# Local transformer layers on eight cores: the row maximum subtracted in PSUM by a matmul, the norm spread without a diagonal, and a new order of calls on every compute engine

## The chip, the cores and the metric

The kernel runs on 8 cores of one Trainium2 chip as one program. The time is device microseconds of the slowest core, and one execution was profiled. Engines are called TensorE (PE in the rows, PEld for its weight loads), VectorE (DVE), ScalarE (ACT), GpSimd (POOL) and SyncE (SP).

## The reference, cut to what matters

Four sublayers follow one another: an attention, a local transformer of six layers, a second attention and a quantised MLP. The change lies only in the second, on 1024 tokens of 128 channels per sequence:

```python
for i in range(6):
    x = attn_layer(shift_tokens(x), Wqkv[i], q_scale[i], k_scale[i], Wo[i]) + x
    x = ffn_layer(shift_tokens(x), ln_g[i], ln_b[i], W1[i], b1[i], W2[i], b2[i]) + x
# attn_layer: 16 heads of 64; q and k are divided by their norms, scaled and rotated
sim = einsum('bhwie,bhwje->bhwij', bq, bk2) * 8.0     # windows of 32 look at 64 keys
sim = where(mask, -finfo.max, sim)
attn = softmax(sim, -1)
out = einsum('bhwij,bhwje->bhwie', attn, bv2)
# ffn_layer
mu = x.mean(-1, keepdims=True)
var = ((x - mu) ** 2).mean(-1, keepdims=True)
xn = (x - mu) / sqrt(var + 1e-05) * g + bln
hg = xn @ W1 + b1                                     # 2 x 341 columns
a, gate = split(hg, 2, -1)
return a * gelu(gate) @ W2 + b2
```

## The kernel before, in words

`local_layers` cuts each layer's 1024 tokens into 8 tiles of 128 (`NT`), so that six layers give 48 tiles (`TILES`). It is a software pipeline: `steps(body)` calls `body(n, ...)` for each step n on each engine's instruction stream, and every engine works through its stream in order. Within one step the tile n is projected and normalised (`on(0)`), tile n-1 is transposed and scored, tile n-2 is mixed, and tile n-3 goes through the output projection. MLP chunks are two tiles wide. In an even step from 4 on, `norm_chunk` is set and the mean and variance of a chunk are made; in the odd step after it, `mlp_chunk` is set and the rest of the norm and the MLP run. These are called even and odd steps below. The order of the calls at the end of each `body` is fixed in the code, and semaphores carry the data dependences.

The path of tile n: TensorE makes six column chunks (`project`, lines 1188 to 1190, three matmuls each). ScalarE reads chunks 0 to 3 twice, as `raw` and as squares `sq` (`read_chunk`, L1363 and L1365). VectorE sums the squares (`sum_squares`, L1587) and guards the sum (`guard`, L1595). GpSimd raises it to the power -1/2 (`inverse_norms`, L1507), and VectorE multiplies (`normalise`, L1602). Side 0 is the queries and side 1 the keys. The rotary embedding then takes `rotate_cosine` on GpSimd (L1513), `rotate_sine` in two halves on VectorE (L1613), and an addition (GpSimd L1529 for queries, `rotate_keys` L1623 on VectorE). GpSimd also makes the table `tab_g` (L1498) and, for 30 tiles, the low part of the next layer's weights `w_lo` (L1536) from the high part that ScalarE makes (`high_weights`, L1380).

Scores are accumulated in `pS` on top of a BF16 mask (L1263, L1267). `less_maximum` on VectorE takes the row maximum (L1660) and writes scores less maximum to `sub` (L1663); `exponentials` on ScalarE reads `sub` (L1427). `denominators` (L1630), the transposes `weight_rows`, the copies `copy_weights`, `mix` (L1247), `scale_mixed` (L1650), `mixed_rows`, `out_project` (L1231) and `close_attention` (L1572) follow. In the norm, `ve` is made on VectorE (L1673), `rs` on GpSimd by a power (L1524), a diagonal of `rs` on VectorE (L1678, two operations a chunk into `rs_diag`), which TensorE multiplies by ones (L1301), and `ln` on VectorE (L1685). `offset` on ScalarE makes `xn` (L1452), and `mlp(t)` follows.

Of the kernel before, what the change touches and what calls it, by code (L numbers as in the profile page):

```python
# [1038 lines left out]
def local_layers(nc, d, W, XR, XA, XF, ident, ones, ones_mean, v_dram):  # L1039
# [3 lines left out]
    with ExitStack() as ctx:  # L1043
# [33 lines left out]
        rs_diag = fsq  # L1077
# [18 lines left out]
        sc_ready, mx_ready, sub_ready, ex_ready, dn_ready, dinv_ready = (  # L1096
            sem(n) for n in ("sc_r", "mx_r", "sub_r", "ex_r", "dn_r", "dinv_r"))
# [3 lines left out]
        f_mean, f_sq, f_var, f_ve, f_rs, f_diag, f_spread, f_ln, f_xn, f_ag, f_gate, f_hid, f_out, f_added = (  # L1101
            sem(f"f_{n}") for n in ("mean", "sq", "var", "ve", "rs", "diag", "spread", "ln", "xn", "ag", "gate", "hid", "out", "added"))
# [69 lines left out]
        def _(pe):  # L1172
            pe.wait_ge(first_zero, 2)

            def body(n, on, norm_chunk, mlp_chunk):
# [172 lines left out]

        @block.scalar
        def _(act):  # L1350
            act.wait_ge(zeros_set, 2)

            def body(n, on, norm_chunk, mlp_chunk):
# [65 lines left out]
                def exponentials(f):  # L1419

                    if not on(1):
                        return
# [52 lines left out]
                high_weights()
                copy_mixed()
                gates(2)
                exponentials(0)
                read_chunk(5)
                exponentials(1)  # L1480
# [3 lines left out]
        def _(pool):  # L1484
# [55 lines left out]
        def _(dve):  # L1540
# [37 lines left out]
            def body(n, on, norm_chunk, mlp_chunk):  # L1578
# [626 lines left out]
```

## Time and profile before

| what | value |
|---|---|
| runs of the kernel before | 1829.05, 1816.51 and 1818.85 us, median 1818.85 |
| profiled execution, span of its slowest core | 1816.4 us |
| spans of the 8 cores in it | 1797.7 to 1816.4 us |
| VectorE busy | 1414.5 us, 78% |
| TensorE busy | 1401.6 us, 77% |
| ScalarE busy | 926.8 us, 51% |
| GpSimd busy | 851.0 us, 47% |

The span runs from the first to the last instruction of a core; the page gives no time of the profiled execution beside its span. Its span lies 2.45 us under the median of the runs. Busy shares average over all four sublayers; the local transformer is roughly the stretch from 368 to 1560 us.

### The profile page before, as it was taken

The numbers are of one execution on the slowest core, as the hardware profiler recorded it, in microseconds if no ns is written. First come the engines' busy times: TensorE is split into PE (matmuls) and PEld (weight loads), VectorE is DVE, ScalarE is ACT, GpSimd is POOL, SyncE is SP. The second block draws the span as 40 slices with busy tenths as digits, with TensorE's granted clock in tenths as the row PEclk, the third lists the DMA queues.
The fourth block names the chain that finished last, engine by engine and source line by source line (L and its number), as shares of the span: only waits on it lengthen the run. The fifth ranks groups of instructions, "written<-read, shape, count | busy, mean of one in ns | idle before, by whom it ended". The sixth has DMA issues, their size and how long they took to land. (4 is left out here: it accounts for less than half of the span.)

```text
span 1816.4 us, 32244 instructions; the slowest of 8 cores (1797.7 to 1816.4 us)
## 1 busy us (share of the span) xinstructions
PE 1401.6 (77%) x12045; PEld 895.8 (49%) x12045; DVE 1414.5 (78%) x2006; ACT 926.8 (51%) x1583; POOL 851.0 (47%) x479
## 2 busy tenths in 40 slices
PE   6398999757787778877788778777788888648964
PEld 4022222235566666666666666666666666412432
DVE  3476866279999999999999999999999998326625
ACT  3034655435556566665665666556566665211532
POOL 0133330267666666656666666576656655000001
PEclk8557989878989899988998998999999998765985
DMA  1320000233333334323433333333433223110000
GB/s 41 99 58 13 2 2 2 64 84 69 78 87 76 83 80 103 72 59 72 106 74 77 71 81 87 71 82 82 100 74 57 60 65 66 24 34 23 3 1 6
DMA packets 250668, 108.38 MB, mean 60 GB/s; under 512 B 230015, under 2 KB 235727, under 8 KB 250098
## 3 DMA queue, kind: packets, MB, share of 16 engines
q1 hardware_dynamic: 250322, 105.73, 25.7%
q8 instruction: 98, 1.61, 0.4%
q0 software_dynamic: 192, 0.59, 0.1%
q14 instruction: 56, 0.46, 0.1%
HBM read 77.55 MB, written 28.13 MB: 58 GB/s over the span
## 5 line engine op out<-in xcount | busy, mean ns | idle before, releaser
L1507 POOL TENSOR_TENSOR lt_rn<-lt_ssg,lt_mhalf 128x16 f32<-128x16 f32 x96 | 280.3, 2920 | 196.0 <-DVE lt_ssg L1595 196.0
L1513 POOL TENSOR_TENSOR lw_rot_c<-lw_qn,lt_tab_g 128x1024 f32<-128x1024 f32 x96 | 251.2, 2617 | 157.9 <-DVE lw_qn L1602 126.3
L633 DVE TENSOR_REDUCE att_row_max<-att_pM 128x1 f32<-128x512 f32 x352 | 220.4, 662 | 94.4 <-PE att_pM L452 75.0
L1613 DVE TENSOR_TENSOR lt_rot_s<-lw_qn,lt_tab_g 128x512 f32<-128x512 f32 x192 | 275.6, 1476 | 4.4
L563 ACT ACTIVATE att_PT<-att_pS 128x1024 f32<-128x1024 f32 (+3 forms) x192 | 167.5, 915 | 122.1 <-PE att_pS L531 92.7
L452 PE MATMUL att_pM<-att_KS,att_QS 75*128 75x512 bf16 x352 | 159.9, 462 | 74.8 <-DMA att_KS<-att_ones_row 36.2
L1602 DVE TENSOR_TENSOR lw_qn<-lt_raw,lt_rn 128x1024 f32<-128x1024 f32 x96 | 167.3, 1743 | 21.6 <-POOL lt_rn L1507 21.6
L1427 ACT ACTIVATE lt_ex<-lt_sub 128x512 f32<-128x512 f32 x96 | 60.5, 631 | 230.2 <-DVE lt_sub L1663 215.9
L1363 ACT ACTIVATE lt_raw<-lt_pP 128x512 f32<-128x512 f32 x192 | 113.8, 593 | 124.9 <-PE lt_pP L1190 122.8
L1188 PE MATMUL lt_pP<-lw_w_hi,lt_x_hi 128*128 128x512 f32 x288 | 153.8, 534 | 14.5 <-DVE lt_x_lo L1554 9.5
L1247 PE MATMUL lt_pZ<-lw_v_blk,lt_ex_t 128*32 128x128 f32 x3072 | 112.6, 291 | 62.5 <-DVE lt_XF L1572 61.4
L452 PEld LDWEIGHTS att_pM<-att_KS,att_QS 75*128 75x128 bf16 x352 | 36.1, 104 | 221.7 <-DVE att_row_max L633 121.4
L531 PE MATMUL att_pS<-att_QS,att_KS 75*128 75x512 bf16 (+3 forms) x384 | 131.4, 396 | 3.3 <-ACT att_PT L563 3.1
L1365 ACT ACTIVATE lt_sq<-lt_pP 128x512 f32<-128x512 f32 x192 | 114.6, 597 | 36.9 <-DVE lt_ss L1587 36.9
L581 POOL CAST att_shift_parts<-att_shift 16x128 bf16<-16x128 f32 x12 | 3.4, 279 | 276.3 <-DVE att_shift L643 276.3
L1247 PEld LDWEIGHTS lt_pZ<-lw_v_blk,lt_ex_t 128*32 128x32 f32 x3072 | 85.1, 115 | 84.4 <-issue 84.1
L1587 DVE TENSOR_REDUCE lt_ss<-lt_sq 128x8 f32<-128x512 f32 x192 | 123.5, 663 | 4.0 <-ACT lt_sq L1365 3.9
L1529 POOL TENSOR_TENSOR lt_rot_s<-lt_rot_s,lw_rot_c 128x1024 f32<-128x1024 f32 x48 | 124.2, 2588 | 0.0
L1189 PE MATMUL lt_pP<-lw_w_lo,lt_x_hi 128*128 128x512 f32 x288 | 120.9, 420 | 0.0
L1190 PE MATMUL lt_pP<-lw_w_hi,lt_x_lo 128*128 128x512 f32 x288 | 120.8, 420 | 0.0
L1231 PE MATMUL lt_pZ<-lt_z_t,lw_w_o 128*128 128x128 f32 x768 | 119.6, 322 | 0.0
L1231 PEld LDWEIGHTS lt_pZ<-lt_z_t,lw_w_o 128*128 128x128 f32 x768 | 116.9, 240 | 0.1
(282 smaller groups left out, 2952.9 us busy)
## 6 DMA issues: line engine op xcount, KB each, us to landing
lw_v_blk<-lt_v SPq DMA_DIRECT2D x384, 128.0 KB, 3.7
lt_v<-lt_v_sb SPq DMA_DIRECT2D x48, 512.0 KB, 2.8
lw_stage<-l_wqkv SPq DMA_DIRECT2D x30, 256.0 KB
att_QS<-q_parts SPq DMA_DIRECT2D x36, 96.0 KB
lw_w_o<-l_wo SPq DMA_DIRECT2D x6, 512.0 KB, 3.9
att_KS<-k_parts SPq DMA_DIRECT2D x12, 192.0 KB
lw_w<-l_w SPq DMA_DIRECT2D x6, 341.0 KB, 4.1
lw_w<-l_w SPq DMA_DIRECT2D x6, 192.0 KB, 4.3
```

What stands on the lines that cost most here:

```text
L452: mm = pe.matmul(pM[at % 2][:, 0:width], QS[:, qb, g, j, qt * P:(qt + 1) * P], KS[:, kg, min(j, KH - 1), kh * CH:kh * CH + width], start=T ...
L531: mm = pe.matmul(pS[h][:, k, c0:CH], KS[:, kg, min(j, KH - 1), i * P:(i + 1) * P], QS[:, qb, g, j, c0:CH], start=True, stop=not causal)
L563: act.activation(PT[:, (2 * i + h) % 4, :, c0:CH], pS[h][:, :, c0:CH], ACT.Exp).then_inc(exps, 1)
L633: dve.tensor_reduce(row_max[:, j * QSLOT + qt, kh:kh + 1], pM[at % 2][:, 0:width], AX.X, ALU.max).then_inc(max_read, 1)
L1188: pe.matmul(pP[c % 2][:, :], x_hi[n % 2][:, :], w_hi[b][:, cols], start=True, stop=False)
L1231: mm = pe.matmul(pZ[:, 0:P], w_o[l % 2][:, h], z_t[:, h], start=(h == 0), stop=(h == HP - 1))
L1247: mm = pe.matmul(pZ[w * WIN:(w + 1) * WIN, h * P:(h + 1) * P], ex_t[:, 4 * f + h, w * WIN:(w + 1) * WIN], v_blk[:, w, 4 * f + h], start=Tr ...
L1507: pool.tensor_tensor(rn[:, side], ssg[:, side], mhalf[:, :].to_broadcast([P, LH]), ALU.pow).then_inc(rn_ready, 1)
L1513: pool.tensor_tensor(rot_c[:, side], qn[:, side], bcast_mid(tab_g[:, 0, side, :], LH), ALU.mult).then_inc(rot_c_ready, 1)
L1529: pool.tensor_tensor(rot_s[:, 0], rot_s[:, 0], rot_c[:, 0], ALU.add).then_inc(rot_q_ready, 1)
L1602: dve.tensor_tensor(qn[:, side], raw[:, side], bcast_last(rn[:, side], LD), ALU.mult).then_inc(qn_ready, 1)
L1613: mm = dve.tensor_tensor(rot_s[:, side, :, 32 * h:32 * h + 32], qn[:, side, :, 32 - 32 * h:64 - 32 * h], bcast_mid(tb, LH), ALU.mult)
```

## The change

Six edits go together.

1. `less_maximum` becomes `maximum_of`: VectorE writes the negated row maximum as BF16 and no longer subtracts. TensorE adds it to the scores in PSUM with one BF16 matmul of 512 columns for each half (`shift`, 96 in all). ScalarE's exponential now reads `pS` instead of `sub`.
2. The diagonal is gone: TensorE spreads `rs` by two 128-column F32 matmuls per chunk, with `rs` broadcast along the stationary operand and the identity moving.
3. to 6. The order of the calls within a step is new on TensorE, ScalarE, GpSimd and VectorE. `shift(1, 2)` and `exponentials(1, 2)` belong to half 1 of tile n-2 and stand early in the following step; `shift(0, 1)` stands at TensorE's end. SyncE's order is unchanged.

The maximum is rounded to BF16; the same value enters numerator and denominator.

```diff
@@ vector
-                        dve.tensor_reduce(mx[:, heads], sc, AX.X, ALU.max).then_inc(mx_ready, 1)
-                        dve.wait_ge(mx_ready, 2 * m + f + 1)
-                        dve.wait_ge(ex_ready, max(2 * (m - 1) + f + 1, 0))
-                        dve.tensor_tensor(sub[:, heads, :], sc, bcast_last(mx[:, heads], 2 * WIN), ALU.subtract).then_inc(sub_ready, 1)
+                        dve.wait_ge(shifted, max(2 * (m - 1) + f + 1, 0))
+                        dve.tensor_reduce(neg_mx[:, heads], sc, AX.X, ALU.max, negate=True).then_inc(mx_ready, 1)
-                    elif part == 1:
-                        dve.wait_ge(f_rs, k + 1)
-                        dve.wait_ge(f_spread, k)
-                        for t in range(FC // P):
-                            mm = dve.tensor_scalar(rs_diag[:, t * P:(t + 1) * P], ident[:, :], rs[:, t:t + 1], None, ALU.mult)
-                        mm.then_inc(f_diag, 1)
@@ tensor
+                def shift(f, lag):
+                    if not on(lag):
+                        return
+                    m = n - lag
+                    pe.wait_ge(mx_ready, 2 * m + f + 1)
+                    pe.matmul(pS[f][:, :], ident_b[:, :], bcast_last(neg_mx[:, 8 * f:8 * f + 8], 2 * WIN),
+                              start=False, stop=True, skip_group_check=True).then_inc(shifted, 1)
-                        pe.wait_ge(f_diag, k + 1)
-                        pe.matmul(pF[:, FC:2 * FC], ones[:, :], rs_diag[:, :], start=True, stop=True).then_inc(f_spread, 1)
+                        pe.wait_ge(f_rs, k + 1)
+                        for t in range(FC // P):
+                            mm = pe.matmul(pF[:, FC + t * P:FC + (t + 1) * P], rs[:, t:t + 1].to_broadcast([P, P]), ident[:, :],
+                                           start=True, stop=True)
+                        mm.then_inc(f_spread, 1)
@@ scalar
-                    act.wait_ge(sub_ready, 2 * m + f + 1)
+                    act.wait_ge(shifted, 2 * m + f + 1)
```

The orders of a step, before and after:

```
VectorE before: norm(2) denominators sum_squares(0) sum_squares(1) guard(0) close_attention
  rotate_keys sum_squares(2) scale_mixed(0) mlp(0) normalise(0) rotate_sine(0) sum_squares(3)
  guard(1) scale_mixed(1) mlp(1) less_maximum(0) split_next norm(0) mlp(2) normalise(1)
  norm(1) less_maximum(1) rotate_sine(1) mlp(3)
VectorE after: sum_squares(0) norm(2) close_attention sum_squares(1) denominators rotate_keys
  guard(0) mlp(0) normalise(0) sum_squares(2) scale_mixed(0) rotate_sine(0) mlp(1)
  sum_squares(3) norm(0) guard(1) split_next maximum_of(0) scale_mixed(1) maximum_of(1)
  mlp(2) normalise(1) mlp(3) rotate_sine(1)
GpSimd before: table inverse_norms(0) rotate_cosine(0) inverse_norms(1) norm power
  rotate queries rotate_cosine(1) w_lo
GpSimd after: inverse_norms(0) table norm power rotate_cosine(0) inverse_norms(1)
  rotate queries w_lo rotate_cosine(1)
TensorE before: project(0) project(1) norm(2) weight_rows out_project project(2) qk_rows(0)
  mlp(0) mix(0) project(3) qk_rows(1) mix(1) norm(0) mlp(1) project(4) score(0) mixed_rows
  norm(1) mlp(2) project(5) score(1) mlp(3)
TensorE after: norm(2) shift(1,2) project(0) out_project weight_rows mlp(0) project(1)
  project(2) norm(0) qk_rows(0) mix(0) mlp(1) qk_rows(1) project(3) norm(1) mix(1) score(0)
  score(1) project(4) mlp(2) mixed_rows project(5) mlp(3) shift(0,1)
ScalarE before: read_chunk(0) read_chunk(1) offset copy_weights read_chunk(2) copy_queries
  gates(0) read_chunk(3) copy_keys squares gates(1) read_chunk(4) high_weights copy_mixed
  gates(2) exponentials(0) read_chunk(5) exponentials(1)
ScalarE after: read_chunk(0) exponentials(1,2) offset read_chunk(1) copy_weights gates(0)
  copy_queries read_chunk(2) squares copy_keys gates(1) read_chunk(3) read_chunk(4) gates(2)
  copy_mixed exponentials(0,1) read_chunk(5) high_weights
```

## Rows read from the trace of the kernel before

**Rows 1.** The page, its head and parts 1 and 2: busy shares, then busy tenths in 40 slices
```profile
span 1816.4 us, 32244 instructions; the slowest of 8 cores (1797.7 to 1816.4 us)
...
DVE  3476866279999999999999999999999998326625
```

**Rows 2.** One line's instructions, then busy time of each engine in one stretch
```profile
L1554 DVE TENSOR_TENSOR lt_x_lo<-lt_XA,lt_x_hi x48: 291/293/581, 367.7 to 1502.0; 128x128 fp32r<-128x128 f32 x48
...
848.00:944.00 96.00, 76.38 (x828) 59.65 (x830) 90.06 (x119) 58.40 (x107) 63.00 (x30) 0.93 0.38 88
```

**Rows 3.** The page, part 5: costly groups of instructions
```profile
L1507 POOL TENSOR_TENSOR lt_rn<-lt_ssg,lt_mhalf 128x16 f32<-128x16 f32 x96 | 280.3, 2920 | 196.0 <-DVE lt_ssg L1595 196.0
L1513 POOL TENSOR_TENSOR lw_rot_c<-lw_qn,lt_tab_g 128x1024 f32<-128x1024 f32 x96 | 251.2, 2617 | 157.9 <-DVE lw_qn L1602 126.3
...
L1613 DVE TENSOR_TENSOR lt_rot_s<-lw_qn,lt_tab_g 128x512 f32<-128x512 f32 x192 | 275.6, 1476 | 4.4
...
L1602 DVE TENSOR_TENSOR lw_qn<-lt_raw,lt_rn 128x1024 f32<-128x1024 f32 x96 | 167.3, 1743 | 21.6 <-POOL lt_rn L1507 21.6
...
L1678 DVE TENSOR_SCALAR lt_fsq<-ident,lt_rs 128x128 f32<-128x128 f32 x48 | 104.2, 2210 | 2.2 <-POOL lt_rs L1524 2.2
...
L1663 DVE TENSOR_TENSOR lt_sub<-lt_pS,lt_mx 128x512 f32<-128x512 f32 x96 | 66.3, 691 | 3.3
```

**Rows 4.** Timeline of one odd step, VectorE and GpSimd: start, duration, engine, instruction, idle before
```profile
925.34 1.28 DVE L1613 TENSOR_TENSOR lt_rot_s<-lw_qn,lt_tab_g 128x512 f32<-128x512 f32 x2
...
928.35 1.22 DVE L1587 TENSOR_REDUCE lt_ss<-lt_sq 128x8 f32<-128x512 f32 x2
929.60 0.17 DVE L1595 TENSOR_SCALAR lt_ssg<-lt_ss 128x16 f32<-128x16 f32 x1
929.68 0.58 DVE L1572 TENSOR_TENSOR lt_XF<-lt_XA,lt_pZ 64x128 f32<-64x128 f32 x2
929.85 2.90 POOL L1507 TENSOR_TENSOR lt_rn<-lt_ssg,lt_mhalf 128x16 f32<-128x16 f32 x1 [2.37 <-DVE lt_ssg L1595]
930.29 1.22 DVE L1623 TENSOR_TENSOR lt_rot_s<-lt_rot_s,lw_rot_c 128x1024 f32<-128x1024 f32 x1
931.43 0.68 DVE L1587 TENSOR_REDUCE lt_ss<-lt_sq 128x8 f32<-128x512 f32 x1
...
934.52 1.22 DVE L1602 TENSOR_TENSOR lw_qn<-lt_raw,lt_rn 128x1024 f32<-128x1024 f32 x1
935.83 3.47 DVE L1613 TENSOR_TENSOR lt_rot_s<-lw_qn,lt_tab_g 128x512 f32<-128x512 f32 x2
935.87 2.88 POOL L1513 TENSOR_TENSOR lw_rot_c<-lw_qn,lt_tab_g 128x1024 f32<-128x1024 f32 x1 [3.12 <-DVE lw_qn L1602]
```

**Rows 5.** Timeline of other tiles, VectorE and GpSimd, where two-input operations meet
```profile
386.11 2.38 POOL L1529 TENSOR_TENSOR lt_rot_s<-lt_rot_s,lw_rot_c 128x1024 f32<-128x1024 f32 x1
386.18 3.39 DVE L1602 TENSOR_TENSOR lw_qn<-lt_raw,lt_rn 128x1024 f32<-128x1024 f32 x1 [2.55 <-POOL lt_rn L1507]
...
393.24 0.72 POOL L1498 TENSOR_TENSOR lt_tab_g<-lw_rotary,lw_qk_gain 128x256 f32<-128x256 f32 x1 [0.68 <-DVE lt_rot_s L1613]
...
900.44 1.73 POOL L1536 TENSOR_TENSOR lw_w_lo<-lw_stage,lw_w_hi 128x512 fp32r<-128x512 f32 x1
...
918.18 0.71 POOL L1524 TENSOR_TENSOR lt_rs<-lt_ve,lt_mhalf 128x2 f32<-128x2 f32 x1
```

**Rows 6.** Timeline, TensorE
```profile
929.24 0.48 PE L1188 MATMUL lt_pP<-lw_w_hi,lt_x_hi 128*128 128x512 f32 x1
...
930.91 0.60 PE L1316 MATMUL lt_pF<-lt_xn,lw_w 128*128 128x256 f32 x2
...
931.87 1.08 PE L1247 MATMUL lt_pZ<-lw_v_blk,lt_ex_t 128*32 128x128 f32 x32
...
954.67 1.39 PE L1247 MATMUL lt_pZ<-lw_v_blk,lt_ex_t 128*32 128x128 f32 x32 [2.06 <-DVE lt_XF L1572]
```

**Rows 7.** Timeline, ScalarE
```profile
927.90 0.53 ACT L1452 ACTIVATE lt_xn<-lt_ln,lw_small 128x256 f32<-128x256 f32 x1
```

More of the change, by code:

```diff
@@ L1063, in local_layers @@
         q_t = sb("q_t", [P, HP, P])
-        sub = sb("sub", [P, LH, 2 * WIN])
         ex = sb("ex", [P, LH, 2 * WIN])
-        mx = sb("mx", [P, LH])
+        neg_mx = sb("neg_mx", [P, LH], BF16)
         dn = sb("dn", [P, LH])
@@ L1100, in local_layers @@
         v_stored, v_loaded = sem("v_stored"), sem("v_loaded")
-        f_mean, f_sq, f_var, f_ve, f_rs, f_diag, f_spread, f_ln, f_xn, f_ag, f_gate, f_hid, f_out, f_added = (
-            sem(f"f_{n}") for n in ("mean", "sq", "var", "ve", "rs", "diag", "spread", "ln", "xn", "ag", "gate", "hid", "out", "added"))
+        f_mean, f_sq, f_var, f_ve, f_rs, f_spread, f_ln, f_xn, f_ag, f_gate, f_hid, f_out, f_added = (
+            sem(f"f_{n}") for n in ("mean", "sq", "var", "ve", "rs", "spread", "ln", "xn", "ag", "gate", "hid", "out", "added"))
         block = ctx.enter_context(nc.Block())
@@ L1463, in body @@
                 read_chunk(0)
+                exponentials(1, 2)
+                offset()
                 read_chunk(1)
-                offset()
                 copy_weights()
+                gates(0)
+                copy_queries()
                 read_chunk(2)
-                copy_queries()
-                gates(0)
+                squares()
+                copy_keys()
+                gates(1)
                 read_chunk(3)
-                copy_keys()
-                squares()
-                gates(1)
                 read_chunk(4)
+                gates(2)
+                copy_mixed()
+                exponentials(0, 1)
+                read_chunk(5)
                 high_weights()
[L1476 to L1480, printed above, removed]
             steps(body)
@@ L1507, in inverse_norms, with rotate_cosine @@
                         pool.tensor_tensor(rn[:, side], ssg[:, side], mhalf[:, :].to_broadcast([P, LH]), ALU.pow).then_inc(rn_ready, 1)
-                    def rotate_cosine(side):
+                def rotate_cosine(side):
+                    if on(0):
                         pool.wait_ge(tab_made, n + 1)
@@ L1536, in body @@
                         pool.tensor_tensor(w_lo[b][:, cols], stage[:, :], w_hi[b][:, cols], ALU.subtract).then_inc(w_lo_ready, 1)
+                inverse_norms(0)
+                make_table()
+                norm_power()
+                rotate_cosine(0)
+                inverse_norms(1)
+                rotate_queries()
+                low_weights()
+                rotate_cosine(1)
             steps(body)
@@ L1707, in split_next @@
                         split_tile(n + 1)
+                sum_squares(0)
                 norm(2)
+                close_attention()
+                sum_squares(1)
                 denominators()
-                sum_squares(0)
-                sum_squares(1)
+                rotate_keys()
                 guard(0)
-                close_attention()
-                rotate_keys()
+                mlp(0)
+                normalise(0)
                 sum_squares(2)
                 scale_mixed(0)
-                mlp(0)
-                normalise(0)
                 rotate_sine(0)
+                mlp(1)
                 sum_squares(3)
+                norm(0)
                 guard(1)
+                split_next()
+                maximum_of(0)
                 scale_mixed(1)
-                mlp(1)
-                less_maximum(0)
-                split_next()
-                norm(0)
+                maximum_of(1)
                 mlp(2)
                 normalise(1)
-                norm(1)
-                less_maximum(1)
+                mlp(3)
                 rotate_sine(1)
-                mlp(3)
             steps(body)
```

88 lines of the change are left out of this document (44 added, 44 removed).

## The prediction

> **What bounds the kernel now.** I read the page's head and its slices first: VectorE stands at nine tenths or more from slice 15 to slice 34, which is the local transformer, and nowhere else [rows 1]. The second view is the start times of one instruction that each tile has once, the low part of the split input: 367.7 to 1502.0 us over 48 tiles, so 1134.3 / 47 = 24.13 us a step and 48.3 us for a pair of an even and an odd step [rows 2]. In a stretch of 96 us of it VectorE is busy for 90.06 us, TensorE for 76.38, GpSimd for 63.00 and ScalarE for 58.40, at a granted clock of 0.93 [rows 2]. So VectorE sets the pace with 45.3 busy us a pair. The third view, the groups by line, shows that a good part of this isn't work. A half of rotate_sine takes 0.64 us when GpSimd is quiet (two in 1.28) [rows 4], but 1.476 in the mean [rows 3]; normalise takes 1.22 us [rows 4], but 1.743 in the mean [rows 3]; an operation of the diagonal, 128 columns, takes 2.21 us [rows 3]. The timeline shows why. rotate_sine starts at 935.83 and rotate_cosine on GpSimd at 935.87; the first half runs, then GpSimd's whole operation, and then the second half: 3.47 us for 1.28 us of work [rows 4]. Two-input operations of the two engines take turns. A power on GpSimd is another thing: rotate_keys runs in 1.22 us in the middle of one [rows 4].
>
> The Trainium skill has this as a rule (SBUF — State Buffer, section "SBUF: two separate sides"): the two engines share a port pair under an exclusive lock that is held for a whole instruction. Rows 4 agree for the multiplications; under a power, which by the rule's wording would hold the pair for 2.90 us too, VectorE's two-input operation isn't held up. If it were, the split of the input in the odd steps, which now comes behind guard(1), would wait up to 2.3 us more, some 50 us in all; I go by the row.
>
> **What the change removes.** Per pair: four subtractions of 0.691 us, 2.8 us, and two diagonal operations of 2.21 us, 4.4 us [rows 3]. These lie on the engine that sets the pace. VectorE's own work after the change is 45.3 less 2.8, less 4.4, less the blocking of rotate_sine, 8 x (1.476 - 0.64) = 6.7, and of normalise, 4 x (1.743 - 1.22) = 2.1: 29.3 us. Of the 3.0 us a pair in which it was idle I keep 2.2 as gaps between instructions. That gives 31.5 us, and blocking and waits are now added anew from the new order.
>
> **What it adds on other engines.** Four BF16 matmuls of 512 columns a pair and two F32 matmuls of 128 columns in place of one of 256. No row has the shift alone; a projection's F32 matmul of 512 columns took 0.48 us [rows 6], which bounds it above, and it can't gain. The spread in its two forms lies between no change and one MLP group of 0.60 us [rows 6]. TensorE has 20 us in 96 free, so I put both at zero of their own and at most 1 us a pair. The negated maximum reads the same 512 columns, and the exponential reads PSUM where other ScalarE reads do; both are zero, within 0.1 us each. SyncE's order is unchanged; the loads that wait for mix(1) keep most of a step.
>
> **What the new order costs.** I laid each step out with the durations of the rows. Per pair:
>
> (a) VectorE has nothing but mlp(0), 0.45 us in odd steps, between guard(0) and normalise(0). The power takes 2.90 us [rows 4], and 0.15 us goes into hops. Before, close_attention (0.58), rotate_keys (1.22), a sum (0.68) and scale_mixed lay over it [rows 4]. Where little did, VectorE waited 2.55 us in the trace [rows 5]. 3.05 + 2.6 = 5.65 us. Everything behind normalise(0) on VectorE waits with it.
>
> (b) The table now follows that power on GpSimd. When an operation of GpSimd follows a power at once and VectorE waits for the same power, GpSimd wins: it starts at 386.11, VectorE's normalise at 386.18, and that takes 3.39 us [rows 5]. The table is 0.72 us [rows 5], so 0.65 us twice, 1.3 us.
>
> (c) In even steps GpSimd now waits for `ve` ahead of rotate_cosine(0) and inverse_norms(1). VectorE makes `ve` just before guard(1). From there run the norm's power (0.71 [rows 5]), the cosine (2.3, its 2.88 less the half of 0.6 that it waited [rows 4]) and the power (2.90), 6.15 us with hops. VectorE has the guard, the split, two maxima and scale_mixed, 2.75 us. Wait: 3.4 us.
>
> (d) In odd steps rotate_cosine(0) starts when normalise(0) ends; a sum and scale_mixed cover 1.25 of its 2.3 us: 1.1 us. (In even steps it is held back, so nothing.) Before, this cost 2.2 us.
>
> (e) inverse_norms(1) is followed at once by the addition for the queries, 2.38 us [rows 5], and normalise(1) is by then what VectorE waits for: the case of (b). 2.3 us in each step, 4.6 us.
>
> (f) At the end of the step only rotate_sine(1) is left to VectorE, against `w_lo` (1.1 to 1.2 us of its 1.73 once it has its turn [rows 5]) and rotate_cosine(1). Laid out in turns this is 3.0 us in an even and 2.4 in an odd step with `w_lo`, 1.9 and 1.3 without; over 30 of 48 tiles 4.6 us a pair.
>
> (g) In odd steps a ring is closed over three engines: `ln` on VectorE is now behind sum_squares(0), `offset` stands on ScalarE ahead of read_chunk(1), and mlp(0) on TensorE ahead of project(1). sum_squares(1) thus waits for `xn` (0.53 [rows 7]), mlp(0) (two groups of 0.60 that overlap, 1.0 [rows 6]), and project(1) with its two reads, 2.2 us (929.24 [rows 6] to 931.43 [rows 4]): it can start 3.8 us after `ln`, and only close_attention, 0.6 us, covers it. 3.2 us.
>
> (h) TensorE stands idle for over 4 us ahead of (g). After an idle time of 2.06 us the mixing matmuls took 1.39 us, against 1.08 at 931.87 [rows 6]; so I take the low clock to cost a third of what it falls on. That adds some 1.15 us to (g). By the Trainium skill (TensorE: Matmul & The Clock Gate, "What's actually happening") the engine has only 1.2 and 2.4 GHz; at 2.4 throughout (h) would be nothing, which is in the range.
>
> (i) At the edge from odd to even steps, mlp(2) hangs behind both scores, hid behind it, mlp(3) and shift(0, 1) behind that; exponentials(0, 1), read_chunk(5) and high_weights are queued on ScalarE behind that shift, and the next read_chunk(0), exponentials(1, 2), weight_rows and only then project(1) behind them. Both sums of squares of the even step come late by 3.0 us, while `w_lo` and rotate_cosine(1) slip behind rotate_sine(1) and relieve (f) by 2.4 us. Net 0.6 us at full clock and up to 3.5 at the low one; I take 1.3 us.
>
> Sum: 31.5 + 5.65 + 1.3 + 3.4 + 1.1 + 4.6 + 4.6 + 3.2 + 1.15 + 1.3 = 57.8 us a pair, 9.5 us more than 48.3. There are 24 pairs; I count 23, since the first and last steps run only part of the calls. 23 x 9.5 = 219 us. The span of 1816.4 us [rows 1] lies 2.45 us under the median of the runs: 1818.85 + 219 = 2038, taken as 2040 us.
>
> **Rivals.**
> (A) TensorE and ScalarE keep ahead and VectorE meets only GpSimd: (g) to (i) fall away, since other streams start their step earlier than I think. For it speaks that TensorE had 20% to spare; against it that `ln` is made inside the step and nothing can run ahead of it. 52.2 us a pair, +3.9 x 23 = +90: 1909 us.
> (B) The low clock takes hold through the step: (g) to (i) at their upper ends, 61.4 us a pair with `w_lo`, 13.1 x 24 = +314: 2133 us. The gaps of over 3 us speak for it; the scores run under waits in which they cost nothing, against it.
> (C) Faster: VectorE's relief decides. This takes that the waits (a), (c) and (g), 12.3 us, are mostly covered: less than about 2.7 us of them left, with the others as they are. The place would be the power: were its result usable well before its 2.90 us are over, (a) and (c) shrink. Then 57.8 - 12.3 = 45.5 us a pair, 23 x -2.8 = -64: 1755 us. All 96 powers are in the mean of 2.92 us [rows 3], and VectorE's waits end with it [rows 5], which speaks against it.
> (D) The shift doesn't do what it says, as the exponential waits longer for the matmul than the subtraction took. It lies a step behind in half 1 and off VectorE, so it would change (i) alone: within rival B.
> (E) The gains and the waits cancel, 48 to 49 us a pair: about 1820 us.
>
> **How the numbers follow.** The forecast has a chance of 0.65, A 0.18, B 0.10, C 0.04, E 0.03. The range goes from under A (A with (b) undone, 50.9 us, +60: about 1880) to B: 1890 to 2130 us. Measurement can't tell changes under about 1% here. Faster by over 1%: 0.04 (C); within 1%: 0.03 (E); slower: 0.93.
>
> **What would show it.** VectorE busy share falls from 94% of the stretch to about 75%; line 1678 and 1663 are gone; the largest waits of VectorE are normalise for the inverse norms (near 3 us at side 0 in each step, over 5 with blocking at side 1 in even steps) and, in odd steps, sum_squares(1) for the squares (3 to 4.5 us); the diagonal's 3.5 us wait of TensorE gives way to longer ones ahead of mlp(0) and mix(1), and the granted clock falls below 0.9. A step takes about 29 us. I am wrong if normalise(0) follows guard(0) at once, if sum_squares(1) doesn't wait, or if step length is under 25 us.

## The result, and the profile after

The changed kernel takes 1972.35 us (median of 4 runs, 1967.08 to 1979.02), against 1821.01 us before in the same comparison: 1.084 times as long, 95% interval 1.080 to 1.087, so 151 us slower. The forecast was 2040 us with a range of 1890 to 2130. Some executions of any kernel here run in a slower state, in which the cores of one die, or of both, show a lower clock; the times and ratios below leave these out.

The page of the changed kernel, head and parts 1 and 2 (part 2 shows the busy tenths of 40 slices):

```profile
span 1968.7 us, 32364 instructions; the slowest of 8 cores (1951.5 to 1968.7 us)
...
PE 1435.8 (73%) x12189; PEld 925.3 (47%) x12189; DVE 1260.6 (64%) x1862; ACT 922.0 (47%) x1583; POOL 832.9 (42%) x479
...
DVE  3566772676666666677776766776677666535615
```

VectorE's nines between slices 15 and 34 [rows 1] are gone: sixes and sevens stand there, and it is busy for 1260.6 us, 154 us less than before, in a span 152 us longer. No engine has nines in that stretch now. The engine that bounded the kernel has been relieved, and the kernel is slower: the time is now in waits of one engine for another.

The instruction that each tile has once (line 1554 before, 1580 now), and busy time in one stretch (us of TensorE, its weight loads, VectorE, ScalarE, GpSimd, then granted clock):

```profile
L1580 DVE TENSOR_TENSOR lt_x_lo<-lt_XA,lt_x_hi x48: 291/293/582, 366.2 to 1646.8; 128x128 fp32r<-128x128 f32 x48
```

```profile
848.00:957.00 109.00, 77.45 (x827) 60.43 (x826) 76.63 (x105) 55.99 (x106) 61.04 (x30) 0.89 0.27 63
```

(1646.8 - 366.2) / 47 = 27.25 us a step against 24.13 [rows 2]: 54.5 us a pair against 48.3. 3.12 us x 48 steps is 150 us, the whole loss. VectorE's share of the stretch fell from 94% to 70%, and the granted clock from 0.93 to 0.89.

The groups that answer to [rows 3], and VectorE's other two large waits (us in total, times, longest):

```profile
L1521 POOL TENSOR_TENSOR lt_rn<-lt_ssg,lt_mhalf 128x16 f32<-128x16 f32 x96 | 278.4, 2900 | 399.3 <-DVE lt_ssg L1621 399.3
L1628 DVE TENSOR_TENSOR lw_qn<-lt_raw,lt_rn 128x1024 f32<-128x1024 f32 x96 | 218.2, 2273 | 165.5 <-POOL lt_rn L1521 165.5
...
L1639 DVE TENSOR_TENSOR lt_rot_s<-lw_qn,lt_tab_g 128x512 f32<-128x512 f32 x192 | 242.6, 1303 | 3.0
...
L1613 DVE TENSOR_REDUCE lt_ss<-lt_sq 128x8 f32<-128x512 f32 x192 | 129.9, 677 | 131.9 <-ACT lt_sq L1378 131.8
```

```profile
DVE lt_neg_mx L1687 <- PE lt_pS L1265: 53.0, 45, 2.1
DVE lt_hid L1716 <- ACT lt_gate L1474: 29.8, 21, 1.6
```

normalise takes 2273 ns in the mean, against 1743, and VectorE is idle 165.5 us ahead of it, against 21.6. rotate_sine has fallen from 1476 to 1303 ns. The sums of squares, for which VectorE never waited long, have 131.9 us of idle time ahead of them.

An odd step on VectorE and GpSimd (it stands for the others in (g), (a) and (b); from normalise(1) on, which isn't shown, it is one of three with long turns):

```profile
934.88 0.67 DVE L1613 TENSOR_REDUCE lt_ss<-lt_sq 128x8 f32<-128x512 f32 x1
935.48 0.47 DVE L1703 SCALAR_TENSOR_TENSOR lt_ln<-lt_cen,lw_small,lt_pF 128x256 f32<-128x256 f32 x1
935.86 0.58 DVE L1598 TENSOR_TENSOR lt_XF<-lt_XA,lt_pZ 64x128 f32<-64x128 f32 x2
941.07 0.69 DVE L1613 TENSOR_REDUCE lt_ss<-lt_sq 128x8 f32<-128x512 f32 x1 [4.62 <-ACT lt_sq L1378]
...
944.16 0.16 DVE L1621 TENSOR_SCALAR lt_ssg<-lt_ss 128x16 f32<-128x16 f32 x1
...
944.40 2.90 POOL L1521 TENSOR_TENSOR lt_rn<-lt_ssg,lt_mhalf 128x16 f32<-128x16 f32 x1 [9.99 <-DVE lt_ssg L1621]
947.27 0.72 POOL L1514 TENSOR_TENSOR lt_tab_g<-lw_rotary,lw_qk_gain 128x256 f32<-128x256 f32 x1
947.33 1.74 DVE L1628 TENSOR_TENSOR lw_qn<-lt_raw,lt_rn 128x1024 f32<-128x1024 f32 x1 [2.50 <-POOL lt_rn L1521]
```

Here stand (g), (a) and (b) of the prediction. `ln` ends at 935.95, and the second sum of squares starts at 941.07 after 4.62 us of idle time. Then guard(0), the power of 2.90 us, 2.50 us of idle time ahead of normalise(0), and 1.74 us for 1.22, since the table of GpSimd got its turn 0.06 us earlier. What lies in the 4.62 us is to be seen on ScalarE and on TensorE:

```profile
935.98 0.51 ACT L1466 ACTIVATE lt_xn<-lt_ln,lw_small 128x256 f32<-128x256 f32 x1 [4.68 <-DVE lt_ln L1703]
```

```profile
936.58 1.19 PE L1327 MATMUL lt_pF<-lt_xn,lw_w 128*128 128x256 f32 x2 [4.39 <-issue]
...
938.07 0.99 PE L1186 MATMUL lt_pP<-lw_w_hi,lt_x_hi 128*128 128x512 f32 x1
```

`xn` waited for `ln`, mlp(0) for `xn` with 4.39 us of idle time on TensorE, and then mlp(0) and project(1) ran at the low clock: the granted clock from 936 to 941 us was 0.50, and project(1)'s first matmul took 0.99 us, against 0.48 in [rows 6].

An even step from the norm's power on:

```profile
977.85 0.76 POOL L1538 TENSOR_TENSOR lt_rs<-lt_ve,lt_mhalf 128x2 f32<-128x2 f32 x1 [4.34 <-DVE lt_ve L1697]
...
978.57 2.37 POOL L1529 TENSOR_TENSOR lw_rot_c<-lw_qn,lt_tab_g 128x1024 f32<-128x1024 f32 x1
980.01 0.69 DVE L1687 TENSOR_REDUCE lt_neg_mx<-lt_pS 128x8 bf16<-128x512 f32 x1 [1.64 <-PE lt_pS L1265]
...
980.90 2.89 POOL L1521 TENSOR_TENSOR lt_rn<-lt_ssg,lt_mhalf 128x16 f32<-128x16 f32 x1
...
983.76 2.36 POOL L1545 TENSOR_TENSOR lt_rot_s<-lt_rot_s,lw_rot_c 128x1024 f32<-128x1024 f32 x1
983.82 3.38 DVE L1628 TENSOR_TENSOR lw_qn<-lt_raw,lt_rn 128x1024 f32<-128x1024 f32 x1 [1.80 <-POOL lt_rn L1521]
...
987.29 4.34 DVE L1639 TENSOR_TENSOR lt_rot_s<-lw_qn,lt_tab_g 128x512 f32<-128x512 f32 x2
```

This is (c), (e) and (f). The norm's power waited 4.34 us for `ve`; the cosine and the second power are queued behind it; VectorE waits 1.64 us for the scores and 1.80 us for the power. At 983.76 the addition gets its turn 0.06 us ahead of normalise(1), which takes 3.38 us, and the sines 4.34 us for 1.28 us of work.

### The profile page after: what moved, and what is told of

It reads as the page before. It is cut to its first block and busy times, and to the rows that moved or that the text cites. A ratio compares the mean times of both kernels' runs of the same rounds, so it can differ in the third digit from the quotient of the medians.

```text
span 1968.7 us, 32364 instructions; the slowest of 8 cores (1951.5 to 1968.7 us)
## 1 busy us (share of the span) xinstructions
PE 1435.8 (73%) x12189; PEld 925.3 (47%) x12189; DVE 1260.6 (64%) x1862; ACT 922.0 (47%) x1583; POOL 832.9 (42%) x479
## 5 line engine op out<-in xcount | busy, mean ns | idle before, releaser
L1628 DVE TENSOR_TENSOR lw_qn<-lt_raw,lt_rn 128x1024 f32<-128x1024 f32 x96 | 218.2, 2273 | 165.5 <-POOL lt_rn L1521 165.5
L1245 PE MATMUL lt_pZ<-lw_v_blk,lt_ex_t 128*32 128x128 f32 x3072 | 133.7, 328 | 161.1 <-DVE lt_z_n L1676 161.1
L1639 DVE TENSOR_TENSOR lt_rot_s<-lw_qn,lt_tab_g 128x512 f32<-128x512 f32 x192 | 242.6, 1303 | 3.0
L1381 ACT ACTIVATE lt_v_sb<-lt_pP 128x512 f32<-128x512 f32 x96 | 57.1, 595 | 340.8 <-PE lt_pP L1188 340.8
L1613 DVE TENSOR_REDUCE lt_ss<-lt_sq 128x8 f32<-128x512 f32 x192 | 129.9, 677 | 131.9 <-ACT lt_sq L1378 131.8
L1245 PEld LDWEIGHTS lt_pZ<-lw_v_blk,lt_ex_t 128*32 128x32 f32 x3072 | 102.5, 130 | 180.8 <-issue 180.3
L1327 PE MATMUL lt_pF<-lt_xn,lw_w 128*128 128x256 f32 x144 | 58.1, 491 | 127.9 <-issue 99.8
L1193 PE MATMUL lt_pT<-ident,lt_rot_s 128*128 128x128 f32 x768 | 104.9, 281 | 51.7 <-ACT lt_ex_t L1399 28.5
L1265 PE MATMUL lt_pS<-lw_k_t,lt_q_t 128*32 128x128 f32 x3072 | 137.9, 337 | 0.0
L1193 PEld LDWEIGHTS lt_pT<-ident,lt_rot_s 128*128 128x128 f32 x768 | 86.4, 144 | 82.6 <-issue 49.3
L1428 ACT ACTIVATE lw_k_t<-lt_pT 64x512 f32<-64x512 f32 x192 | 113.7, 592 | 19.2 <-PE lt_pT L1193 15.9
```

The source lines that it names most:

```text
L1193: mm = pe.transpose(pT[bank][:, k * P:(k + 1) * P], src(k), ident[:, :])
L1245: mm = pe.matmul(pZ[w * WIN:(w + 1) * WIN, h * P:(h + 1) * P], ex_t[:, 4 * f + h, w * WIN:(w + 1) * WIN], v_blk[:, w, 4 * f + h], start=Tr ...
L1265: mm = pe.matmul(pS[f][w * WIN:(w + 1) * WIN, h * P:(h + 1) * P], q_t[:, 4 * f + h, w * WIN:(w + 1) * WIN], k_t[:, 4 * f + h, :, k0:k0 + 2 ...
L1613: dve.tensor_reduce(ss[:, side, 8 * half:8 * half + 8], sq[:, half].rearrange("p (h n) -> p h n", n=LD), AX.X, ALU.add).then_inc(ss_done, 1)
L1628: dve.tensor_tensor(qn[:, side], raw[:, side], bcast_last(rn[:, side], LD), ALU.mult).then_inc(qn_ready, 1)
L1639: mm = dve.tensor_tensor(rot_s[:, side, :, 32 * h:32 * h + 32], qn[:, side, :, 32 - 32 * h:64 - 32 * h], bcast_mid(tb, LH), ALU.mult)
```

## The experiments

Every time is compared with the kernel before on the same chip, whose medians were 1820.5, 1820.1, 1815.6 and 1816.6 us in the four comparisons. A pair is again an even and an odd step, and there are 24. The theory is the prediction's: the content of the change relieves VectorE, and the new order costs more than that in waits that can be named. The rivals: that the content itself costs (the matmul and the longer way to the exponential), and that no single move helps since another wait stands behind it.

**Content in the old order.** The calls of all four engines in their order of before, with the new contents:

```diff
 TensorE:  ... mixed_rows norm(1) mlp(2)
+          shift(0,1)
           project(5) score(1) mlp(3)
+          shift(1,1)
```

> Both edits of content (maximum by matmul, spread without diagonal), but the calls of every engine in their order of before; the shifts stand behind mlp(2) and mlp(3) on TensorE, the exponentials where they were. My theory: the whole loss is the new order, and the content is a gain. VectorE loses 2.8 us (subtractions) and 4.4 us (diagonal) of 48.3 us a pair of steps, TensorE at 38.4 busy us a pair is close behind, so 41 to 43.5 us a pair and 1675 to 1720 us. Rival: the matmul and the longer way from maximum to exponential cost more than they free, so the content alone isn't faster: 1800 us or more.

Measured: 1733.17 us, ratio 0.954 (0.948 to 0.960). The content is a gain of 87 us, though the time lies 13 us above the theory's range. The new order alone thus costs 1972 - 1733 = 239 us.

**The spread alone**, in the kernel before:

```diff
-pe.matmul(pF[:, FC:2 * FC], ones[:, :], rs_diag[:, :], start=True, stop=True)
+for t in range(FC // P):
+    mm = pe.matmul(pF[:, FC + t * P:FC + (t + 1) * P], rs[:, t:t + 1].to_broadcast([P, P]), ident[:, :], ...)
-norm(1)        # VectorE: the two diagonal operations
```

> The kernel before with one edit, the spread without the diagonal. My theory: the two diagonal operations are 2.2 us each because they take turns with GpSimd's two-input operations, and all of it lies on VectorE: 3.5 to 4.4 us a pair less, 1713 to 1735 us. Rival: the blocking moves to the next two-input operation, normalise or rotate_sine, and only some 0.5 us a pair is won: about 1805 us.

Measured: 1740.82 us, 0.956 (0.952 to 0.960), 3.3 us a pair. Some 6 us above the theory's range: a part of the turns moved, as the rival had it. The sines at the end of an even step, and their group in the page:

```profile
934.37 4.33 DVE L1615 TENSOR_TENSOR lt_rot_s<-lw_qn,lt_tab_g 128x512 f32<-128x512 f32 x2
```

```profile
L1615 DVE TENSOR_TENSOR lt_rot_s<-lw_qn,lt_tab_g 128x512 f32<-128x512 f32 x192 | 342.8, 1826 | 4.4
```

Before, these two took 1.28 us there [rows 4], since the diagonal had sat out GpSimd's operations. Now they take 4.33, and the group's mean is up from 1476 ns [rows 3].

**The shift alone**, in the kernel before:

```diff
-dve.tensor_tensor(sub[:, heads, :], sc, bcast_last(mx[:, heads], 2 * WIN), ALU.subtract)
+pe.matmul(pS[f][:, :], ident_b[:, :], bcast_last(neg_mx[...], 2 * WIN), start=False, stop=True, ...)
```

> The kernel before with the other edit of content alone: maximum by BF16 matmul in PSUM, the diagonal kept. With the spread alone at 1741 us and both at 1733 us, the subtractions gave 8 us where their 2.8 us a pair would give 65. Theory now: a subtraction reads PSUM and doesn't take turns with GpSimd, so it lay over GpSimd's operation; without it the half of rotate_sine behind it waits as long: 0 to 1 us a pair here too, 1797 to 1821 us, with rotate_sine's mean above 1.6 us. Rival: the two edits overlap, and alone the shift gives its 2.8 us a pair: 1755 to 1775 us.

Measured: 1851.72 us, 1.017 (1.013 to 1.021), so between 1.3% and 2.1% slower. Neither the theory's range nor the rival's holds it, though one sign of the theory came: the sines' mean rose to 1607 ns. TensorE shows what both had left out, and a row of VectorE what it cost there:

```profile
938.81 0.61 PE L1278 MATMUL lt_pS<-lt_neg_mx,lt_ident_b 128*128 128x512 bf16 x1 [5.56 <-DVE lt_neg_mx L1685]
938.91 0.94 PE L1187 MATMUL lt_pP<-lw_w_hi,lt_x_hi 128*128 128x512 f32 x1
```

```profile
L1637 DVE TENSOR_TENSOR lt_rot_s<-lw_qn,lt_tab_g 128x512 f32<-128x512 f32 x192 | 300.8, 1607 | 4.4
...
L1707 DVE SCALAR_TENSOR_TENSOR lt_ln<-lt_cen,lw_small,lt_pF 128x256 f32<-128x256 f32 x24 | 11.5, 480 | 57.3 <-PE lt_pF L1310 57.3
```

shift(1) stands on TensorE ahead of the next step's project(0). In even steps VectorE takes the maximum behind the diagonal, so TensorE's whole queue waits 5.56 us, and the first projection after it runs at a granted clock of 0.50 (938 to 941 us), with a matmul of 0.94 us, where 0.48 stands in [rows 6]. The norm's spread is queued behind both, and VectorE, which opens its step with `ln`, waits 57.3 us for it in all, against 0.8 before.

**The shift alone, later**: shift(1) behind the next step's project(0) and project(1).

```diff
 TensorE:
-shift(1,1)                                 # end of the step
 project(0) project(1)
+shift(1,2)
 ScalarE: read_chunk(0) read_chunk(1)
+exponentials(1,2)
 VectorE:
-norm(2) denominators sum_squares(0) sum_squares(1) guard(0)
+norm(2) sum_squares(0) sum_squares(1) guard(0) denominators
```

> The kernel with the shift alone (1852 us), with shift(1) moved from the end of a step to the next step behind project(0) and project(1) on TensorE, its exponential behind read_chunk(1) on ScalarE, and denominators behind guard(0) on VectorE. Theory: shift(1) stood at the head of TensorE's queue and waited 5.6 us in even steps for the maximum behind the diagonal; nothing behind it could start and the clock fell. With the projections ahead of it most of this goes: 3 us a pair or more won, 1760 to 1800 us. Rival: the loss is in VectorE's turns with GpSimd, which this leaves: 1830 us or more.

Measured: 1808.97 us, 0.996 (0.993 to 0.999). 43 us come back, or 38 by the two ratios, less than the 52 at least that the theory had, but far from the rival. The wait ahead of `ln` is gone:

```profile
L1707 DVE SCALAR_TENSOR_TENSOR lt_ln<-lt_cen,lw_small,lt_pF 128x256 f32<-128x256 f32 x24 | 11.3, 470 | 2.4 <-PE lt_pF L1310 2.4
```

55 us of waiting went with the matmul's place at the head of the in-order queue, so that place was most of the loss. Three moves were made together, and no run separates them.

**Both contents, shift later**: the same three moves on the first experiment's kernel.

> Both edits of content in the old order (1733 us), with the same three moves of the late shift. Theory: TensorE's wait ahead of shift(1) is shorter here, as the diagonal is gone (3.5 us at most), so 1 to 2 us a pair are won: 1690 to 1715 us. Rival: VectorE is the bound there and its turns with GpSimd stay, so nothing is won: 1725 us or more.

Measured: 1737.59 us, 0.957 (0.953 to 0.961), the same as without the move. The rival's number holds, and its cause is half of the account. The group of the sines, and two waits of VectorE:

```profile
L1639 DVE TENSOR_TENSOR lt_rot_s<-lw_qn,lt_tab_g 128x512 f32<-128x512 f32 x192 | 375.9, 1998 | 4.8 <-issue 0.4
L1628 DVE TENSOR_TENSOR lw_qn<-lt_raw,lt_rn 128x1024 f32<-128x1024 f32 x96 | 167.8, 1748 | 35.1 <-POOL lt_rn L1521 35.1
...
L1716 DVE SCALAR_TENSOR_TENSOR lt_hid<-lt_pF,lw_small,lt_gate 85x256 f32<-85x256 f32 x24 | 11.5, 481 | 22.3 <-ACT lt_gate L1474 22.3
```

The sines take 1998 ns, against 1476 before and 1826 with the spread alone. Together with the spread the shift is worth 8 us in the first experiment and 3 here, which runs of these lengths hardly tell apart from nothing, where 2.8 us a pair would be 65. Against the spread alone, the 66.4 us of subtractions are gone from VectorE. In their place the sines take 33.1 us more (375.9 for 342.8), VectorE waits 12.9 us longer for the inverse norms (35.1 for 22.2), and 15.9 us longer for the gates (22.3 for 6.4). So the turns with GpSimd took half of what was freed, and two waits for other engines most of the rest. A subtraction reads PSUM and doesn't take turns: all 96 of the kernel before took 0.69 us, 25 of them wholly inside a multiplication or an addition of GpSimd. One of them stands just ahead of rotate_sine(1), and without it those sines meet more of GpSimd's operation.

**The norm's power later** in the changed kernel, term (c):

```diff
 inverse_norms(0) make_table
-norm_power
 rotate_cosine(0) inverse_norms(1)
+norm_power
 rotate_queries low_weights rotate_cosine(1)
```

> The changed kernel with one move: the norm's power on GpSimd behind inverse_norms(1), as before the change, instead of ahead of rotate_cosine(0). My theory, term (c): the 3.4 us by which inverse_norms(1) comes late in even steps go, and 1.1 us of turns between rotate_cosine(0) and rotate_sine(0) come back: 2 to 2.5 us a pair, 1912 to 1927 us. Rival: nothing is won, since the maxima of even steps wait for the scores (2 us) whatever GpSimd does: 1960 us or more.

Measured: 1883.60 us, 1.036 (1.031 to 1.040): 89 us or 3.7 us a pair, more than the theory's 2 to 2.5.

```profile
L1628 DVE TENSOR_TENSOR lw_qn<-lt_raw,lt_rn 128x1024 f32<-128x1024 f32 x96 | 190.5, 1984 | 137.2 <-POOL lt_rn L1521 137.1
...
L1613 DVE TENSOR_REDUCE lt_ss<-lt_sq 128x8 f32<-128x512 f32 x192 | 129.7, 676 | 107.8 <-ACT lt_sq L1378 107.5
```

More than term (c) moved: normalise takes less time too (2273 to 1984 ns), and the waits ahead of the sums fell from 131.9 to 107.8 us. Why the sums come earlier was not tested.

**guard(0) earlier** in the changed kernel, term (a):

```diff
 sum_squares(1)
+guard(0)
 denominators rotate_keys
-guard(0)
 mlp(0) normalise(0)
```

> The changed kernel with one move: guard(0) on VectorE ahead of denominators and rotate_keys instead of behind them. My theory, term (a): 2.6 us of work then lie over the power of 2.90 us in each step, so 2.5 us a step, 5 us a pair are won: 1845 to 1865 us. Rival: the power, which would share the port with rotate_keys, or rings over TensorE and ScalarE take the place: above 1920 us.

Measured: 1874.51 us, 1.030 (1.024 to 1.036): 98 us, 4.1 us a pair, where the theory had 5 and the rival under 2.

```profile
L1628 DVE TENSOR_TENSOR lw_qn<-lt_raw,lt_rn 128x1024 f32<-128x1024 f32 x96 | 245.1, 2553 | 94.7 <-POOL lt_rn L1521 94.5
```

The idle time ahead of normalise(0), term (a), fell from 133 to 18 us in all. Rotate_keys, now under the power, wasn't held up by it: 46 of its 48 operations ran inside one, in 1.16 to 1.23 us. The waits for the scores fell by 46 us as well, but the wait ahead of normalise(1) grew from 32 to 76 us, normalise's own mean to 2553 ns and that of the sines to 1473.

**project(1) earlier** in the changed kernel, term (g):

```diff
 TensorE: project(0)
+project(1)
 out_project weight_rows mlp(0)
-project(1)
 ScalarE: read_chunk(0)
+read_chunk(1)
 exponentials(1,2) offset
-read_chunk(1)
```

> The changed kernel with project(1) behind project(0) on TensorE and read_chunk(1) behind read_chunk(0) on ScalarE, so that sum_squares(1) no longer hangs behind ln, offset and mlp(0). My theory: the wait of 4.6 us in each odd step goes, 4 to 5 us a pair, 1850 to 1875 us. Rival: another member of the ring is late next (weight_rows, mlp(0) or the gates) and under 2 us a pair is won: above 1925 us.

Measured: 1869.97 us, 1.027 (1.022 to 1.032): 102 us, 4.3 us a pair, as the theory had it. The waits ahead of the sums are gone, 3.9 us in place of 131.9:

```profile
L1613 DVE TENSOR_REDUCE lt_ss<-lt_sq 128x8 f32<-128x512 f32 x192 | 129.7, 676 | 3.9 <-ACT lt_sq L1378 2.3
```

**All three moves together:**

> The changed kernel with three moves: project(1) and read_chunk(1) early, guard(0) right behind sum_squares(1) on VectorE, and the norm's power behind inverse_norms(1) on GpSimd. My theory: the three waits (4.6 us in odd steps, 2.5 to 3.0 us in each step, 3.4 us in even steps) are what made the change slower; 54.5 us a pair falls to 43 to 46 us, since rotate_cosine(0) blocks VectorE again in even steps and the table stays: 1700 to 1770 us. Rival: the waits are replaced by others and it stays above 1820 us.

Measured: 1696.84 us, 0.932 (0.929 to 0.935), 276 us below the changed kernel and 3 below the theory's range; the three gains alone add up to 289. So three moves, each aimed at one wait, give back more than the 239 us that the new order cost, and their gains are nearly independent. A stretch of it, and two groups of VectorE:

```profile
848.00:944.00 96.00, 79.78 (x910) 63.10 (x908) 90.81 (x118) 63.96 (x119) 65.99 (x32) 0.98 0.35 87
```

```profile
L1639 DVE TENSOR_TENSOR lt_rot_s<-lw_qn,lt_tab_g 128x512 f32<-128x512 f32 x192 | 318.6, 1698 | 3.0
...
L1628 DVE TENSOR_TENSOR lw_qn<-lt_raw,lt_rn 128x1024 f32<-128x1024 f32 x96 | 196.4, 2046 | 40.5 <-POOL lt_rn L1521 40.3
```

VectorE is busy for 95% again, and the turns are back: 2046 ns for 1220 of work and 1698 for 640.

**rotate_sine(1) in the next step.** From there:

```diff
 VectorE:
+sum_squares(0) norm(2) sum_squares(1) guard(0) close_attention denominators
+rotate_sine(1,1) rotate_keys mlp(0) normalise(0) sum_squares(2) scale_mixed(0)
+sum_squares(3) guard(1) rotate_sine(0) mlp(1) norm(0) split_next maximum_of(0)
+scale_mixed(1) maximum_of(1) mlp(2) normalise(1) mlp(3)
 TensorE: mlp(0) project(2)
+project(3)
 ScalarE: read_chunk(2)
+read_chunk(3)
 squares copy_keys
```

> From the kernel with three moves (1697 us): rotate_sine(1) moves to the next step behind denominators; sum_squares(3) and guard(1) move ahead of rotate_sine(0); project(3) and read_chunk(3) come earlier. Theory: VectorE's two-input operations then run while GpSimd computes a power, and its other operations while GpSimd multiplies; some 4 us a pair of turns go, until TensorE at 38 to 40 busy us a pair is next: 1600 to 1650 us. Rival: the sum of the turns is fixed by the work of both engines on the port, or the power starts later as rotate_cosine(1) holds it up: 1680 us or more.

Measured: 1661.69 us, 0.914 (0.909 to 0.919), just above the theory's range. The turns did go:

```profile
L1613 DVE TENSOR_REDUCE lt_ss<-lt_sq 128x8 f32<-128x512 f32 x192 | 130.0, 678 | 106.2 <-ACT lt_sq L1378 106.2
L1640 DVE TENSOR_TENSOR lt_rot_s<-lw_qn,lt_tab_g 128x512 f32<-128x512 f32 x192 | 121.6, 673 | 0.0
L1621 DVE TENSOR_SCALAR lt_ssg<-lt_ss 128x16 f32<-128x16 f32 x96 | 66.8, 696 | 3.3
```

The sines take 673 ns against 1698, 197 us less in all. Yet the kernel gained only 35 us. The guards, which read 16 columns, now wait for GpSimd themselves and take 50 us more (696 ns for 175), and VectorE waits 106.2 us for the squares, against 5.0 in the kernel with three moves. What makes the squares late here wasn't tested. On GpSimd, the low weights wait up to 4.10 us for ScalarE's part of them, with rotate_cosine(1) behind:

```profile
914.14 1.28 POOL L1553 TENSOR_TENSOR lw_w_lo<-lw_stage,lw_w_hi 128x512 fp32r<-128x512 f32 x1 [4.10 <-ACT lw_w_hi L1393]
...
915.38 2.38 POOL L1529 TENSOR_TENSOR lw_rot_c<-lw_qn,lt_tab_g 128x1024 f32<-128x1024 f32 x1
...
916.77 1.01 DVE L1621 TENSOR_SCALAR lt_ssg<-lt_ss 128x16 f32<-128x16 f32 x1
...
919.86 1.23 DVE L1640 TENSOR_TENSOR lt_rot_s<-lw_qn,lt_tab_g 128x512 f32<-128x512 f32 x2
```

The 16-column guard at 916.77 takes 1.01 us, until GpSimd's multiplication ends, for the 0.17 of [rows 4]; the sines at 919.86 run under the power in 1.23 us.

**The low weights last**, and **with it project(4) earlier:**

```diff
 GpSimd: rotate_queries
-low_weights
 rotate_cosine(1)
+low_weights
 TensorE, only in the second kernel: norm(1)
+project(4)
 mix(1) score(0) score(1)
-project(4)
 mlp(2)
```

> From the kernel with rotate_sine(1) in the next step (1662 us), one of the last kernel's two moves alone: the low weights behind rotate_cosine(1) on GpSimd, project(4) left behind the scores. Both moves gave 84 us. Theory: most of it is this one, since GpSimd waited 101 us in all ahead of the low weights, with rotate_cosine(1), the next power and normalise(0) queued behind: 1590 to 1615 us. Rival: it is project(4) ahead of mix(1), which fills TensorE's wait and lets mlp(2) and the rest of the step start early: 1635 us or more.

> From the fastest kernel so far (1662 us): project(4) ahead of mix(1) on TensorE, and the low weights behind rotate_cosine(1) on GpSimd. Theory: TensorE waits 1.5 us ahead of mix(1) and GpSimd up to 4 us ahead of the low weights, with rotate_cosine(1) behind; filling both lets mlp(2) and the next power start 0.5 to 1 us earlier a step: 1620 to 1650 us. Rival: the chain from the sines over mix(1) and the scores to the second half's maximum sets the step, and neither move touches it: within 10 us of 1662.

Measured: 1629.36 us, 0.897 (0.892 to 0.901), with the first alone, and 1575.79 us, 0.868 (0.865 to 0.872), with both. The steps are 32 and 54 us. So project(4), made second, is the larger one, as the rival of the first had it, though 1629 us lies between the rival's 1635 or more and the theory's 1590 to 1615; project(4) without the other move was not run. The sum is far more than the theory of the second allowed (1620 to 1650).

```profile
848.00:944.00 96.00, 89.72 (x1052) 71.00 (x1051) 79.70 (x132) 73.91 (x137) 81.56 (x38) 1.00 0.40 97
```

Now TensorE is busy for 89.72 us of 96 at a granted clock of 1.00, VectorE for 79.70: TensorE is now the busiest engine, at 93%. This kernel is 13% faster than the one before. Why moving three matmuls of a step (0.48, 0.40 and 0.40 us in a quiet projection, and overlapping) gives 1.1 us a step isn't settled. The granted clock of that stretch is up from 0.96 to 1.00, and the same 12189 matmuls keep TensorE busy for 1316.7 us in place of 1355.5, which may be a part of it.

## Why the prediction was right, and where its sizes were off

The direction and the mechanism held; the growth of 219 us was 68 us too large. By the terms of the sum, in us a pair:

| term | predicted | measured |
|---|---|---|
| VectorE's own work | 29.3 | 76.63 / 2 less the turns = 29.1 |
| gaps between instructions | 2.2 | 0.4 (the rest) |
| (a) and (c), waits for the powers | 9.05 | 165.5 / 24 + 53.0 / 24 = 9.1 |
| (b), (d), (e), (f), turns | 11.6 | 4 x (2.273 - 1.22) + 8 x (242.6 / 192 - 0.64) = 9.2 |
| (g), (h), (i), the rings | 5.65 | (131.9 + 29.8) / 24 = 6.7 |
| sum | 57.8 | 54.5 |

(76.63 us is VectorE's busy time in the stretch of 109 us, two pairs. 53.0 us is its wait for the scores, which lies inside (c). The sines are taken by their busy time, 242.6 us, as the mean of 1303 ns counts the overlap of two halves; the prediction's 6.7 us of blocking has this flaw too, by 0.3 us.)

- **Own work** held. **Gaps** were mis-sized by 1.8 us: I kept 2.2 of the 3.0 us of idle time of before. They weren't gaps: before, too, they were short waits, the largest 26 us in all for the results of mix and 22 for the inverse norms.
- **(a)** held in its place and size: VectorE waits 3.01 us ahead of normalise(0) in each even step and 2.49 in each odd one with an MLP, against 3.05 and 2.6. Moving guard(0) takes most of it out and is worth 98 us.
- **(c)** held: 1.64 + 1.80 = 3.44 us against 3.4. I had the whole of it ahead of normalise(1); half stands ahead of the maximum, since the scores are late as well. Its removal was worth 89 us, other effects included.
- **(b), (e)** held as mechanism: GpSimd's next operation wins each time that both wait for a power. (b) is 0.52 us in all 48 steps, against 0.65. (e) is the largest error in the turns: it is 2.16 us in 23 of the 24 even steps, but only 1.0 in the mean of the odd ones, 3.2 us a pair against 4.6. In most odd steps VectorE first waits 1.6 us for the gates, and the addition is partly over by then. **(d)** is 1.24 us against 1.1.
- **(f)** is 3.06 us in an even step with the low weights and 2.16 without, against 3.0 and 1.9. In odd steps it goes with (i). The sum is 3.6 us a pair, against 4.6.
- **(g), (h)** held: 4.62 us against 3.2 + 1.15. Its removal was worth 102 us.
- **(i)** held as put, an exchange of a wait for a turn. In 11 of the 24 even steps the two sums of squares wait 2.1 to 2.6 us together (3.0 in the prediction), and in each odd step ahead of these the last sines meet no operation of GpSimd. In three even steps, the one that starts at 965.26 among them, the sums wait 0.03 us, and the last sines ahead took 4.1 us. Over all even steps the wait is 31.7 us, 1.3 a pair.
- What the sum had at nothing is the wait for the gates ahead of `hid`, 29.8 us or 1.2 a pair, inside odd steps. It covers a part of (e), so the two errors belong together.

The end of an odd step and the start of the even step behind it, with the exchange of (i):

```profile
904.99 1.29 DVE L1639 TENSOR_TENSOR lt_rot_s<-lw_qn,lt_tab_g 128x512 f32<-128x512 f32 x2
...
906.80 0.69 DVE L1613 TENSOR_REDUCE lt_ss<-lt_sq 128x8 f32<-128x512 f32 x1 [0.52 <-ACT lt_sq L1378]
...
909.88 0.69 DVE L1613 TENSOR_REDUCE lt_ss<-lt_sq 128x8 f32<-128x512 f32 x1 [1.78 <-ACT lt_sq L1378]
```

Of the signs, a step took 27.25 us for about 29, and the wait and blocking at side 1 in even steps came to 4.0 us, where over 5 was forecast.

Counting 23 pairs was wrong too, in the other direction: 24 x 6.2 = 149 us is the loss.

Rival A (1909 us) fell with the 131.9 us ahead of the sums; B (2133) with rings of 6.7 us a pair and a clock of 0.89 in the stretch, against 0.93 before. C and E needed the waits to be covered, and none was. D missed what the shift alone shows: the matmul can cost by its place in the queue. In the new order it costs little: TensorE waits for the maximum twice in all ahead of a shift, and ScalarE 12.2 us in all for the shifts.

What I did not foresee is on the other side, in the content. I priced the subtractions at 2.8 us a pair off VectorE; in the old order the shift is worth 3 to 8 us in all with the spread, and a loss or 0.4% without it, by its place. In the new order no run has the subtractions, so their worth there stays open: VectorE's own work came out at 29.1 us, but turns and waits can grow in answer.

The Trainium skill's rule (SBUF — State Buffer, "SBUF: two separate sides") agrees for the multiplications, each 3.4 us turn above being one. Under the powers it does not, and the measurement decides: at 919.86 in the kernel with the late sines, and for rotate_keys in the kernel with guard(0) moved (1.16 us inside the power), VectorE's two-input operations ran through.

## What to carry to other kernels

Before a reordering is judged, write down for each instruction with a long latency elsewhere (here a power of 2.90 us) what its waiting engine does meanwhile; here three such waits were worth more than the whole cost of the new order. When two engines take turns, the work between their shared operations is cover: in the old order, of 66 us of subtractions taken away at most 8 were won. An order that puts each engine's shared operations under the other's free ones ends the turns (rotate_sine from 1698 to 673 ns), but look at once at what waits next: of 197 us, 35 were won. A matmul that waits at the head of TensorE's queue holds up everything behind it, and what follows can run at the low clock (0.50 behind both waits shown).

## What the runs showed of the hardware

- A power on GpSimd takes 2.90 us for 16 columns and 0.71 for 2, by these two about 0.16 us a column, and VectorE's two-input operations run beside it (1.16 to 1.23 us for rotate_keys).
- When both engines wait for a turn they alternate, operation by operation, and of two that become ready at the end of the same GpSimd instruction, GpSimd's starts 0.06 us earlier and wins in all cases shown; in the changed kernel normalise(0) took 1.74 us for 1.22 in all 48 steps.
- A VectorE operation with one input of 16 columns also waits for a multiplication of GpSimd: 1.01 us instead of 0.17, and 696 ns in the mean of the kernel with the late sines. The Trainium skill (SBUF — State Buffer, "Who interferes with whom") names tensor_scalar among those that can take both ports; this trace agrees.
